# Attention's turn from batches 0 and 1 to batches 2 and 3: layer-norm statistics one tile per softmax step, the root on GpSimd, batch 3 normalised into its own buffer

## The chip, the cores and the metric

One core of one Trainium2 chip runs the whole program. The metric is the device time of one execution in microseconds (us), as a median of runs. TensorE (PE in the profile, its weight loads PEld), VectorE (DVE), ScalarE (ACT), GpSimd (POOL) and SyncE (SP, which issues most DMAs) each work through a list of their own in order, and wait for one another by semaphores.

## The reference, cut to what matters

Four sub-layers follow each other on `x` of 4 batches x 512 tokens x 512 features. The change lies in the third, the gated cross attention, and in where the router weights of the fourth are scaled.

```python
def _layernorm(x, axis=-1, eps=1e-05):
    m = jnp.mean(x, axis=axis, keepdims=True)
    v = jnp.var(x, axis=axis, keepdims=True)
    return (x - m) / jnp.sqrt(v + eps)
...
x = x + jnp.tanh(g_xattn[0]) * _L0_xattn_ref(_layernorm(x, axis=-1), fside_BxS2xS2_0, ctx_1024)
x = x + jnp.tanh(g_ffn[0]) * _L0_ffn_ref(_layernorm(x, axis=-1), L0_ffn_w_fc, L0_ffn_w_proj)
x = x + jnp.tanh(g_xattn[1]) * _L1_xattn_ref(_layernorm(x, axis=-1), ctx_1024, mask_BxS2_bf1, L1_xattn_Wq, L1_xattn_Wk, L1_xattn_Wv, L1_xattn_Wo)
x = x + jnp.tanh(g_ffn[1]) * _L1_ffn_ref(_layernorm(x, axis=-1), L1_ffn_router_w, L1_ffn_norm_w, L1_ffn_gate_w, L1_ffn_up_w, L1_ffn_down_w)
```

The attention has 16 query heads of 128 features on 8 key heads; q comes from the normalised `x`, k and v from `ctx_1024`; the masked softmax runs over 512 keys. The router of the fourth sub-layer multiplies `norm_w * (x * rsqrt(mean square))` by `router_w`.

## The kernel before, in words

`x` stays in SBUF as `xt` (`x_tok`, 16 tiles of 128 tokens x 512 features, 4 tiles per batch). Products are made in three parts: each operand is split into a high and a low half (`_hi`, `_lo`), ScalarE copying the high half out of PSUM and DVE subtracting it to get the low half.

The attention (stage C) takes the batches in two pairs (`bp` 0: batches 0 and 1, `bp` 1: batches 2 and 3). For each pair it loops over 8 groups of weights; `group` on each engine works through four heads `u` = 0 to 3: two query heads of the pair's first batch, then two of its second. Inside a head there are four **softmax steps** `i` of 128 query rows. In step `i` of head `u` TensorE makes the scores of head `u+1` (`scores`, L1826 to L1828), turns the normalised probabilities of head `u` (`turn`, L1987), and does a share of a query product or of the attended product (`attend_part`, L1994 to L1997). DVE takes the row maximum of the scores (`row_max`, L1462) and the low half of the turned probabilities (L1493); ScalarE makes their high half (L1001) and the exponentials (L974); GpSimd multiplies the exponentials by the inverse row sums (`normalize`, L686) and splits the next group's weights (`split_q`, `split_k`, `split_v`, `split_out`, L595 and L597). At the end of heads 1 and 3 `project_out` multiplies by `Wo`, and DVE adds the result to `x_tok` (L1537).

Seven of the eight groups run in a hardware loop. The last group of `bp` 0 is written out and carries the **turn to batches 2 and 3**, which need their layer norm, their transposes and the high and low halves of these. Its order is set by hand, by the table `NEXT` and by conditions on `u` and `i`:

- head 2, step 0: DVE takes the statistics of batch 2 (`next_stats`, four BN_STATS, L1137, and four aggregates, L1140), in front of the next row maximum;
- head 2, step 1: ScalarE makes the square root (`ln_std`, L808), which needs another activation table than the exponential; DVE waits for it, inverts it (L1146) and normalises four tiles into `xn` (`x_normed`, L1149);
- head 2, step 3 and end: `next_turn` on TensorE (L1876) transposes the chunks of batch 2, four of `x_normed` and two of `ctx_raw`, through three PSUM banks; ScalarE copies (`next_hi`, L898), DVE subtracts (`next_lo`, L1373). At the very end DVE takes the statistics of batch 3;
- head 3: root, inverse and normalising of batch 3 into the same `xn`, which must wait until TensorE has transposed batch 2 out of it; then its six chunks, and TensorE waits for the last low half before `project_out`.

```python
    NEXT = {2: {3: (0,), TT: (1, 2, 3, 4, 5)}, 3: {1: (0,), 2: (1,), 3: (2, 3), TT: (4, 5)}}
    ...
            for k in steps.get(i, ()):
                next_turn(nb, k, NEXT_BANKS)
    ...
                    if steps:
                        pe.wait_ge(s_cl, (nb + 1) * CN)
```

At the start of `bp` 1 DVE makes the penalties of the new masks and multiplies the router weights by `norm_w` (L1550); both were loaded by SP at the kernel's start (L515, L516). The last group of `bp` 1 prepares the router (`router=True`): there the roots are already made by GpSimd as a power of -0.5 (`inverse_root`, L691) and corrected by DVE in four dependent small operations (`root_inverse`, L1420 to L1423).

## Time and profile before

| what | value |
|---|---|
| median of 3 runs | 1636.24 us (1631.03 to 1636.88) |
| the profiled execution: its time, its span | 1635.4 us, 1633.6 us |
| mean granted TensorE clock of its span | 0.951 of full speed |
| busy in the span: PE, PEld, DVE, ACT, POOL | 1428.0, 1144.0, 1025.8, 771.0, 563.3 us |
| the turn to batches 2 and 3 in the trace | about 847 to 885 us |

Busy times are sums over stages with different limits, so they only say that TensorE is the engine to look at. A timeline row gives the start from the beginning of the span, the duration, engine and line, what is written and read, a count where equal instructions follow each other, and in brackets the idle time ahead of it with what ended it. Start to start, instructions of one engine can follow closer than their durations, since they overlap a little.

### The profile page before, as it was taken

What the parts mean: (1) busy time and instruction counts of PE and PEld (TensorE: products, weight loads), DVE (VectorE), ACT (ScalarE), POOL (GpSimd) and SP (SyncE); (2) the same over time, 40 slices, a digit from 0 to 9 for tenths busy, and PEclk for the clock granted to TensorE, in tenths of its full rate; (3) what the DMA queues carried; (4) which work ended last, traced back from release to release, by engine and by line L of the source; (5) the groups of instructions that cost most, each with busy time, mean ns of one, the idle gap of its engine ahead of it and who ended that gap; (6) DMA issues with size and microseconds to landing.
All of it is one profiled execution on the core that took longest, in us unless ns stands there. A gap on an engine that the chain in (4) does not pass through costs nothing. (4 is left out here: it accounts for less than half of the span.)

```text
span 1633.6 us, 23798 instructions
## 1 busy us (share of the span) xinstructions
PE 1428.0 (87%) x7114; PEld 1144.0 (70%) x7115; DVE 1025.8 (63%) x2190; ACT 771.0 (47%) x1452; POOL 563.3 (34%) x590
## 2 busy tenths in 40 slices
PE   1468787887999999999987999999999997299996
PEld 1246565566788888888866788888888875178885
DVE  6886867554666666666666666666666678973332
ACT  2445454454554545545453554554545544264442
POOL 1143424324323333332331323423333322145554
PEclk8579898999999999999998999999999999699999
DMA  4201000010000000001001100000100005736555
GB/s 181 103 26 39 26 13 0 1 62 33 21 13 19 32 13 32 19 30 44 19 13 51 53 14 19 32 13 20 32 13 32 0 26 193 258 78 117 107 110 77
DMA packets 56302, 81.08 MB, mean 50 GB/s; under 512 B 3440, under 2 KB 32624, under 8 KB 56256
## 3 DMA queue, kind: packets, MB, share of 16 engines
q1 hardware_dynamic: 47520, 60.07, 10.8%
q0 software_dynamic: 8736, 20.45, 7.0%
q8 instruction: 22, 0.36, 0.1%
q14 instruction: 24, 0.20, 0.0%
HBM read 61.90 MB, written 18.61 MB: 49 GB/s over the span
## 5 line engine op out<-in xcount | busy, mean ns | idle before, releaser
L686 POOL TENSOR_SCALAR probs<-probs,row_sum_inv 128x512 f32<-128x512 f32 x256 | 176.7, 697 | 461.1 <-DVE row_sum_inv L1481 461.1
L1001 ACT ACTIVATE probsT_hi<-ps 128x512 fp32r<-128x512 f32 x256 | 150.9, 590 | 242.2 <-PE ps L1987 242.1
L974 ACT ACTIVATE probs<-masked_scores,neg_max 128x512 f32<-128x512 f32 x256 | 184.8, 722 | 31.0 <-DVE neg_max L1462 29.7
L1462 DVE CUSTOM_DVE_ANT_0 masked_scores<-ps,penalty 128x512 f32<-128x512 f32 x256 | 174.8, 684 | 31.5 <-DVE x_tok L1537 14.8
L1493 DVE TENSOR_TENSOR probsT_lo<-ps,probsT_hi 128x512 fp32r<-128x512 f32 x256 | 176.6, 690 | 28.4 <-ACT probsT_hi L1001 25.0
L1987 PE MATMUL ps<-ident,probs 128*128 128x128 f32 x1024 | 153.9, 273 | 2.9 <-DVE probsT_lo L1493 2.0
L1987 PEld LDWEIGHTS ps<-ident,probs 128*128 128x128 f32 x1024 | 128.4, 142 | 37.2 <-DVE probsT_lo L1493 2.8
L1537 DVE SCALAR_TENSOR_TENSOR x_tok<-ps,y_gate,x_tok 128x512 f32<-128x512 f32 x128 | 96.0, 751 | 61.9 <-PE ps L1828 60.2
L1520 DVE TENSOR_TENSOR oT_lo<-ps,oT_hi 128x512 fp32r<-128x512 f32 x64 | 44.3, 692 | 133.5 <-ACT oT_hi L1013 133.5
L1826 PE MATMUL ps<-kT_hi,qT_hi 128*128 128x512 f32 x256 | 109.9, 429 | 6.9 <-DVE neg_max L1462 3.9
L1826 PE MATMUL ps<-xT_hi,wq_hi 128*128 128x512 f32 x256 | 111.3, 435 | 0.4 <-PE ps L1849 0.4
L1994 PE MATMUL ps<-probsT_hi,v_hi 128*128 128x512 f32 x256 | 107.6, 420 | 0.0
L1826 PE MATMUL ps<-wo_hi,oT_hi 128*128 128x512 f32 x256 | 100.2, 392 | 3.2 <-DVE ctxT_lo L1373 1.7
L1997 PE MATMUL ps<-probsT_lo,v_hi 128*128 128x512 f32 x256 | 102.1, 399 | 0.0
L1828 PE MATMUL ps<-kT_hi,qT_lo 128*128 128x512 f32 x256 | 101.3, 396 | 0.0
L1827 PE MATMUL ps<-xT_lo,wq_hi 128*128 128x512 f32 x256 | 101.1, 395 | 0.0
L1828 PE MATMUL ps<-xT_hi,wq_lo 128*128 128x512 f32 x256 | 101.0, 395 | 0.0
L1995 PE MATMUL ps<-probsT_hi,v_lo 128*128 128x512 f32 x256 | 100.6, 393 | 0.0
L1827 PE MATMUL ps<-kT_lo,qT_hi 128*128 128x512 f32 x256 | 100.6, 393 | 0.0
L1827 PE MATMUL ps<-wo_lo,oT_hi 128*128 128x512 f32 x256 | 99.9, 390 | 0.0
L1828 PE MATMUL ps<-wo_hi,oT_lo 128*128 128x512 f32 x256 | 99.7, 390 | 0.0
L643 POOL TENSOR_TENSOR relu_sq_lo<-relu_sq,relu_sq_hi 128x512 fp32r<-128x512 f32 x40 | 51.8, 1295 | 136.9 <-ACT relu_sq_hi L878 126.2
(339 smaller groups left out, 3391.4 us busy)
## 6 DMA issues: line engine op xcount, KB each, us to landing
wq_raw<-in_L_xattn_Wq SPq DMA_DIRECT2D x16, 512.0 KB, 3.3
wo_raw<-in_L_xattn_Wo SPq DMA_DIRECT2D x16, 512.0 KB, 3.3
x_tok<-in_x SPq DMA_DIRECT2D x4, 1024.0 KB, 6.3
gate_up<-in_fside_BxS2xS SPq DMA_DIRECT2D x4, 1024.0 KB, 6.1
out_y<-x_tok SPq DMA_DIRECT2D x4, 1024.0 KB, 9.3
normed_rows<-d_x_normed SPq DMA_DIRECT2D x4, 1024.0 KB, 8.1
expert_raw<-in_L_ffn_gate_w SPq DMA_DIRECT2D x8, 512.0 KB, 8.8
expert_raw<-in_L_ffn_up_w SPq DMA_DIRECT2D x8, 512.0 KB, 9.4
```

The source lines that it names most:

```text
L686: ins = G.tensor_scalar(pr[h][:, i, :], pr[h][:, i, :], rinv[h][:, i:i + 1], 1.0, ALU.mult, ALU.mult)
L974: A.activation(pr[h][:, i, :], sm[i][:, :], ACT.Exp, bias=nbias[h][:, i:i + 1], scale=-1.0, accum_out=rsum[h][:, i:i + 1]).then_inc(s_exp[ ...
L1001: A.activation(pTh[:, i, :], ps[:, 2 + i % 2, :], ACT.Copy).then_inc(s_pth, 1)
L1462: V.tensor_tensor_reduce(out=sm[i][:, :], in0=ps[:, i % 2, :], in1=pen[:, bl, :], scale=-SCALE, scalar=3.0e38, op0=ALU.add, op1=ALU.min, a ...
L1493: V.tensor_tensor(pTl[:, i, :], ps[:, 2 + i % 2, :], F32R_AS_F32(pTh[:, i, :]), ALU.subtract).then_inc(s_ptl[i % 2], 1)
L1826: T.matmul(bank, ah, bh, start=first, stop=False)
L1827: T.matmul(bank, ah, bl_, start=False, stop=False)
L1828: return T.matmul(bank, al, bh, start=False, stop=last)
L1987: mm = T.transpose(ps[:, 2 + i % 2, j * P:(j + 1) * P], pr[h][:, j, i * P:(i + 1) * P], ident[:, :])
L1994: T.matmul(ps[:, 5, :], vh[bl][:, i, :], pTh[:, i, :], start=(i == 0), stop=False)
L1995: T.matmul(ps[:, 5, :], vl[bl][:, i, :], pTh[:, i, :], start=False, stop=False)
L1997: mm = T.matmul(ps[:, 5, :], vh[bl][:, i, :], pTl[:, i, :], start=False, stop=(i == TT - 1))
```

## The change

- In the last group of `bp` 0, DVE takes one BN_STATS tile of batch 2 in each softmax step of head 0 and one of batch 3 in each step of head 1 (`mid_stats`), with the four aggregates at the end of each of these heads, and `variance + eps` of all eight tiles at the end of head 1.
- GpSimd makes the power of -0.5 after the normalising of head 2's probabilities, ahead of the split of q, k and v; DVE corrects it in head 2, step 1, ahead of the row maximum (`early_root`). ScalarE's roots (`ln_std`) go away there, and their table loads with them.
- Batch 2 is normalised two tiles at a time in steps 1 and 2 of head 2, batch 3 at the end of head 2 into `xn_last` (`x_normed_last`), a new buffer at the end of stage C's memory.
- The loads of `norm_w` and `router_w` move from the kernel's start to behind the first two stores of `x` in `bp` 1, since their place is now shared with `xn_last`; the scaling by `norm_w` moves from the start of `bp` 1 to the end of head 0 of its last group. The constants of the semaphore chains follow.

```diff
     wvl = buf(pc, "wv_lo", [P, CT, DH], FP32R)
+    xn_last = buf(pc, "x_normed_last", [P, TT, D], FP32)
...
-        sp.dma_start(nw_raw[:, :], norm_w.partition_broadcast(NE)).then_inc(s_din, 16)
-        sp.dma_start(rw_raw[:, :], router_w).then_inc(s_din, 16)
...
                 for b in range(2):
                     store_x(b)
+                sp.wait_ge(s_ct, B * CN)
+                sp.dma_start(nw_raw[:, :], norm_w.partition_broadcast(NE)).then_inc(s_din, 16)
+                sp.dma_start(rw_raw[:, :], router_w).then_inc(s_din, 16)
...
             normalize(n0 + 2, 0)
+            if last:
+                inverse_root(0, early_rstd[:, 2 * TT:], early_x[:, :], 2 * TT)
...
-                if steps and u == 3:
-                    ln_std(LN_C + nb)
...
-                    if steps and u == 2 and i == 1:
-                        ln_std(LN_C + nb)
...
+        def mid_stats(b, j):
+            ins = V.bn_stats(stats[:, j, :], xt[:, b * TT + j, :])
+            if j == TT - 1:
+                early_sums(b, ins)
+
+        def mid_apply(b, tiles_):
+            for j in tiles_:
+                n = b * TT + j
+                ins = V.tensor_scalar((xn_last if b == B - 1 else xn)[:, j, :], xt[:, n, :], early_mv[:, n, 0:1],
+                                      early_rstd[:, n:n + 1], ALU.subtract, ALU.mult)
+            if j == TT - 1:
+                ins.then_inc(s_cxn, 1)
...
                 for i in range(TT):
+                    if following is not None and u == 2 and i == 1:
+                        early_root(following, 2 * TT, 0)
                     if more_s:
                         row_max(n + 1, i, 1 - h, ((u + 1) // 2) % 2)
...
-                    if steps and u == 2 and i == 0:
-                        next_stats(nb)
-                    if steps and i == (1 if u == 2 else 0):
-                        next_norm(nb)
+                    if following is not None and u < 2:
+                        mid_stats(following + u, i)
+                    if steps and u == 2 and i in (1, 2):
+                        mid_apply(nb, (2 * i - 2, 2 * i - 1))
...
                     inverse_sum(n + 1, TT - 1, 1 - h)
+                if following is not None and u == 1:
+                    early_variance(following, 2 * TT)
+                if following is not None and u == 2:
+                    mid_apply(following + 1, range(TT))
+                if router and u == 0:
+                    dve.wait_ge(s_din, 32)
+                    V.tensor_tensor(rw_raw[:, :], rw_raw[:, :], nw_raw[:, :], ALU.mult).then_inc(s_rws, 1)
...
-                if steps and u == 2:
-                    next_stats(nb + 1)
...
-                dve.wait_ge(s_din, 32)
-                V.tensor_tensor(rw_raw[:, :], rw_raw[:, :], nw_raw[:, :], ALU.mult).then_inc(s_rws, 1)
...
-                src = xn[:, j, k * P:(k + 1) * P] if k < DT else ctx_raw[:, b % 2, j, (k - DT) * P:(k - DT + 1) * P]
+                src = (xn_last if b == B - 1 else xn)[:, j, k * P:(k + 1) * P] if k < DT else ctx_raw[:, b % 2, j, (k - DT) * P:(k - DT + 1) * P]
```

Line numbers shift a little with the new code: L1462, L1493 and L1481 of before are L1475, L1508 and L1494 of the change. `ISA masked_scores` is the row maximum, `probsT_lo` the low half of the turned probabilities, `row_sum_inv` the inverse row sum. On DVE, head 1, from its third step to the output projection's additions, there stands before:

```order
L1462 ISA masked_scores,neg_max<-ps,penalty 128x512
L1462 ISA neg_max 128x1
L1493 TENSOR_TENSOR probsT_lo<-ps,probsT_hi 128x512
L1481 RECIPROCAL row_sum_inv<-row_sum 128x1
L1462 ISA masked_scores,neg_max<-ps,penalty 128x512
L1462 ISA neg_max 128x1
L1493 TENSOR_TENSOR probsT_lo<-ps,probsT_hi 128x512
L1481 RECIPROCAL row_sum_inv<-row_sum 128x1 x2
L1520 TENSOR_TENSOR oT_lo<-ps,oT_hi 128x512
```

and in the change:

```order
L1475 ISA masked_scores,neg_max<-ps,penalty 128x512
L1475 ISA neg_max 128x1
L1508 TENSOR_TENSOR probsT_lo<-ps,probsT_hi 128x512
L1494 RECIPROCAL row_sum_inv<-row_sum 128x1
L1446 BN_STATS stats<-x_tok 128x6
L1475 ISA masked_scores,neg_max<-ps,penalty 128x512
L1475 ISA neg_max 128x1
L1508 TENSOR_TENSOR probsT_lo<-ps,probsT_hi 128x512
L1494 RECIPROCAL row_sum_inv<-row_sum 128x1
L1446 BN_STATS stats<-x_tok 128x6
L1428 BN_AGGR early_mean_var<-stats 128x2 x4
L1494 RECIPROCAL row_sum_inv<-row_sum 128x1
```

One statistics tile now stands behind the low half of every step, and so ahead of the next step's row maximum; the aggregates stand at the end. Head 0 gets the same for batch 2.

On DVE, head 2, from its first step on, there stands before:

```order
L1462 ISA masked_scores,neg_max<-ps,penalty 128x512
L1462 ISA neg_max 128x1
L1493 TENSOR_TENSOR probsT_lo<-ps,probsT_hi 128x512
L1137 BN_STATS stats<-x_tok 128x6 x4
L1140 BN_AGGR mean_var<-stats 128x2 x4
L1462 ISA masked_scores,neg_max<-ps,penalty 128x512
L1462 ISA neg_max 128x1
L1493 TENSOR_TENSOR probsT_lo<-ps,probsT_hi 128x512
L1481 RECIPROCAL row_sum_inv<-row_sum 128x1
L1146 RECIPROCAL rstd<-std 128x4
L1149 TENSOR_SCALAR x_normed<-x_tok,mean_var,rstd 128x512 x4
L1462 ISA masked_scores,neg_max<-ps,penalty 128x512
```

and in the change, from the same place behind the first low half:

```order
L1420 TENSOR_TENSOR mean_var<-early_rstd 128x8
L1421 TENSOR_TENSOR mean_var<-mean_var,early_variance 128x8
L1422 TENSOR_SCALAR mean_var<-mean_var 128x8
L1423 TENSOR_TENSOR early_rstd<-early_rstd,mean_var 128x8
L1475 ISA masked_scores,neg_max<-ps,penalty 128x512
L1475 ISA neg_max 128x1
L1508 TENSOR_TENSOR probsT_lo<-ps,probsT_hi 128x512
L1494 RECIPROCAL row_sum_inv<-row_sum 128x1
L1453 TENSOR_SCALAR x_normed<-x_tok,early_mean_var,early_rstd 128x512 x2
L1475 ISA masked_scores,neg_max<-ps,penalty 128x512
L1475 ISA neg_max 128x1
L1508 TENSOR_TENSOR probsT_lo<-ps,probsT_hi 128x512
```

The four small corrections stand where eight statistics instructions stood, and the normalising of batch 2 is cut in two, its second half behind the third step's low half.

On DVE, from the end of head 2 into head 3, there stands before:

```order
L1520 TENSOR_TENSOR oT_lo<-ps,oT_hi 128x512
L1373 TENSOR_TENSOR xT_lo<-ps,xT_hi 128x512 x3
L1373 TENSOR_TENSOR ctxT_lo<-ps,ctxT_hi 128x512 x2
L1137 BN_STATS stats<-x_tok 128x6 x4
L1140 BN_AGGR mean_var<-stats 128x2 x4
L1493 TENSOR_TENSOR probsT_lo<-ps,probsT_hi 128x512
L1146 RECIPROCAL rstd<-std 128x4
L1149 TENSOR_SCALAR x_normed<-x_tok,mean_var,rstd 128x512 x4
L1493 TENSOR_TENSOR probsT_lo<-ps,probsT_hi 128x512
```

and in the change:

```order
L1453 TENSOR_SCALAR x_normed_last<-x_tok,early_mean_var,early_rstd 128x512 x4
L1542 TENSOR_TENSOR oT_lo<-ps,oT_hi 128x512
L1373 TENSOR_TENSOR xT_lo<-ps,xT_hi 128x512 x3
L1373 TENSOR_TENSOR ctxT_lo<-ps,ctxT_hi 128x512 x2
L1508 TENSOR_TENSOR probsT_lo<-ps,probsT_hi 128x512 x2
```

Batch 3's normalising moves from head 3 to the front of head 2's `oT_lo`, and its statistics leave this place.

## Rows read from the trace of the kernel before

**Rows 1.** Busy time by stage. Columns: stretch, its length, PE, PEld, DVE, ACT, POOL busy, granted clock, DMA.

```profile
846.90:850.50 3.60, 3.58 (x22) 2.79 (x20) 3.08 (x6) 1.89 (x4) 0.99 (x2) 1.00 0.00 0
850.50:854.50 4.00, 1.35 (x7) 0.98 (x7) 3.11 (x11) 1.35 (x3) 0.52 (x1) 1.00 0.00 2
854.50:857.80 3.30, 0.04 (x1) 0.00 (x0) 2.10 (x6) 2.81 (x4) 0.17 (x1) 0.56 0.00 0
857.80:861.60 3.80, 3.75 (x11) 3.17 (x12) 3.20 (x9) 2.56 (x6) 1.39 (x2) 0.50 0.00 0
...
874.20:878.80 4.60, 4.51 (x18) 4.12 (x19) 2.02 (x4) 1.57 (x3) 0.00 (x0) 0.50 0.01 4
```

**Rows 2.** Waits of TensorE, 846.9 to 885 us: total, times, longest.

```profile
PE ps L1826 <- DVE neg_max L1462: 2.7, 1, 2.7
```

**Rows 3.** Timeline of TensorE in the turn, heads 2 and 3.

```profile
857.85 1.12 PE L1876 MATMUL ps<-ident,x_normed 128*128 128x128 f32 x4 [3.30 <-DVE x_normed L1149]
...
865.17 1.16 PE L1876 MATMUL ps<-ident,ctx_raw 128*128 128x128 f32 x8 [0.79 <-DVE xT_lo L1373]
...
874.29 1.11 PE L1876 MATMUL ps<-ident,x_normed 128*128 128x128 f32 x4 [7.08 <-DVE x_normed L1149]
...
884.68 0.50 PE L1826 MATMUL ps<-wo_hi,oT_hi 128*128 128x512 f32 x1 [1.74 <-DVE ctxT_lo L1373]
```

**Rows 4.** Timeline of DVE, head 2.

```profile
848.10 0.69 DVE L1462 CUSTOM_DVE_ANT_0 masked_scores<-ps,penalty 128x512 f32<-128x512 f32 x1 [0.22 <-DVE x_tok L1537]
...
849.48 2.46 DVE L1137 BATCH_NORM_STATS2 stats<-x_tok 128x6 f32<-128x512 f32 x4
...
852.39 0.69 DVE L1462 CUSTOM_DVE_ANT_0 masked_scores<-ps,penalty 128x512 f32<-128x512 f32 x1
...
855.66 0.18 DVE L1146 RECIPROCAL rstd<-std 128x4 f32<-128x4 f32 x1 [1.90 <-ACT std L808]
855.88 1.91 DVE L1149 TENSOR_SCALAR x_normed<-x_tok,mean_var,rstd 128x512 f32<-128x512 f32 x4
...
863.73 0.69 DVE L1520 TENSOR_TENSOR oT_lo<-ps,oT_hi 128x512 fp32r<-128x512 f32 x1 [1.94 <-ACT oT_hi L1013]
```

**Rows 5.** Timeline of TensorE in head 1: first score, last attended product.

```profile
831.08 0.48 PE L1826 MATMUL ps<-kT_hi,qT_hi 128*128 128x512 f32 x1
...
838.43 0.40 PE L1997 MATMUL ps<-probsT_lo,v_hi 128*128 128x512 f32 x1
```

**Rows 6.** Timeline of DVE in head 1, from head 0's last instruction on.

```profile
831.56 0.69 DVE L1520 TENSOR_TENSOR oT_lo<-ps,oT_hi 128x512 fp32r<-128x512 f32 x1 [3.48 <-ACT oT_hi L1013]
...
832.76 0.68 DVE L1462 CUSTOM_DVE_ANT_0 masked_scores<-ps,penalty 128x512 f32<-128x512 f32 x1
...
837.54 0.69 DVE L1493 TENSOR_TENSOR probsT_lo<-ps,probsT_hi 128x512 fp32r<-128x512 f32 x1
```

**Rows 7.** Timeline of DVE, roots corrected in the last group of batches 2 and 3.

```profile
1333.49 0.62 DVE L1421 TENSOR_TENSOR mean_var<-mean_var,early_variance 128x4 f32<-128x4 f32 x1
...
1373.09 0.17 DVE L1420 TENSOR_TENSOR mean_var<-early_rstd 128x8 f32<-128x8 f32 x1 [0.66 <-POOL early_rstd L691]
...
1373.90 2.26 DVE L1441 TENSOR_SCALAR d_x_normed<-x_tok,early_mean_var,early_rstd 128x512 f32<-128x512 f32 x4
```

**Rows 8.** Timeline of POOL: head 3's last normalising, and work beside those roots.

```profile
861.99 0.70 POOL L686 TENSOR_SCALAR probs<-probs,row_sum_inv 128x512 f32<-128x512 f32 x1 [0.57 <-DVE row_sum_inv L1481]
...
1333.41 1.37 POOL L686 TENSOR_SCALAR probs<-probs,row_sum_inv 128x512 f32<-128x512 f32 x2 [0.76 <-DVE row_sum_inv L1481]
...
1371.42 1.64 POOL L691 TENSOR_TENSOR early_rstd<-early_variance,exponent 128x8 f32<-128x8 f32 x1 [16.99 <-DVE early_variance L1432]
```

**Rows 9.** Timeline of DVE: the router scaling, and waits in the two places it concerns.

```profile
894.55 0.68 DVE L1550 TENSOR_TENSOR router_raw<-router_raw,norm_raw 8x512 f32<-8x512 f32 x1
...
898.07 0.69 DVE L1472 TENSOR_TENSOR v_lo<-ps,v_hi 128x512 fp32r<-128x512 f32 x1 [1.63 <-ACT v_hi L985]
...
1326.45 0.69 DVE L1520 TENSOR_TENSOR oT_lo<-ps,oT_hi 128x512 fp32r<-128x512 f32 x1 [1.22 <-ACT oT_hi L1013]
```

More of the change, by code:

```diff
@@ L469, in flamingo_gated_kernel @@
     block = persistent.enter_context(nc.Block())
-    LN_B, LN_C, LN_D = 0, B, 2 * B
+    LN_B, LN_C, LN_D = 0, B, B + 3
     CN = DT + CT
@@ L1373, in next_lo, with penalties @@
             V.tensor_tensor(lo, ps[:, bank, :], F32R_AS_F32(hi), ALU.subtract).then_inc(s_cl, 1)
-        def penalties(bp):
-            ch = Chain(dve, c_dve, C_BASE + 4 * (bp + 1) + 2 * bp)
+        def penalties(bp, base):
+            ch = Chain(dve, c_dve, base)
             dve.wait_ge(s_min, bp * 32 + 32)
@@ L1405, in _ @@
                 next_lo(b, k, FIRST_BANKS[(b * CN + k) % 2])
-        penalties(0)
+        penalties(0, C_BASE + 4)
         iteration(B, False, True, False)
         dve.wait_ge(s_bdone, LEAD + B)
-        base = C_BASE + 12
+        base = C_BASE + 6
         rc = Chain(dve, c_dve, base)
@@ L1432, in early_variance, with early_root @@
             V.tensor_scalar(early_x[:, 0:n], early_mv[:, b * TT:b * TT + n, 1], LN_EPS, None, ALU.add).then_inc(s_var, 1)
-        def early_root(b, n):
+        def early_root(b, n, root):
             root_inverse(early_rstd[:, b * TT:b * TT + n], early_x[:, 0:n],
-                         mv[:, :, :].rearrange("p j c -> p (j c)")[:, 0:n], b + 1)
+                         mv[:, :, :].rearrange("p j c -> p (j c)")[:, 0:n], root)
         def early_apply(b):
@@ L1497, in group @@
                     if router and u == 3 and i == 0:
-                        early_root(1, TT)
+                        early_root(1, TT, 2)
                     if router and u == 3 and i in (1, 2):
                         V.bn_stats(late_stats[:, i - 1, :], xt[:, 2 * TT + i - 1, :])
-                    if steps and u == 2 and i == 0:
-                        next_stats(nb)
-                    if steps and i == (1 if u == 2 else 0):
-                        next_norm(nb)
+                    if following is not None and u < 2:
+                        mid_stats(following + u, i)
+                    if steps and u == 2 and i in (1, 2):
+                        mid_apply(nb, (2 * i - 2, 2 * i - 1))
                     for k in steps.get(i, ()):
@@ L1512, in group @@
                 if router and u == 1:
-                    early_root(0, TT)
+                    early_root(0, TT, 1)
                 if router and u in (1, 3):
@@ L1547, in _ @@
             if bp:
-                penalties(1)
-                dve.wait_ge(s_din, 32)
-                V.tensor_tensor(rw_raw[:, :], rw_raw[:, :], nw_raw[:, :], ALU.mult).then_inc(s_rws, 1)
+                penalties(1, base + rc.n)
+                rc.base += 2
+                base += 2
             lo_q(n0, 0, bank=0)
@@ L1594, in _ @@
         router_lo(1, (0, 1))
-        early_root(2, 2 * TT)
+        early_root(2, 2 * TT, 3)
         early_apply(2)
```

## The prediction

> **What bounds the kernel now.** I read the page first: TensorE is busy in most of the span, so a gain has to come from time in which it stands or runs at its lower clock. Then the busy time by stage, around the place of the change. Up to 850.5 us TensorE is busy all the time at full clock (1.00, the 2.4 GHz level); from there to about 885 us it is not [rows 1]: 1.35 us of work in 4.00, next to nothing in 3.30, and then two stretches, of 3.80 and 4.60 us, in which it is busy but the granted clock is 0.50, the 1.2 GHz level. Both follow idle time: in the first case the clock fell during the 3.30 us (0.56 granted there), after another wait shortly before. Next the waits of TensorE in this stretch: 2.7 us for a row maximum [rows 2], and two for `x_normed`, which the timeline shows with their places [rows 3]: the first turned chunk of batch 2 starts at 857.85 after 3.30 us, the context chunks of batch 2 at 865.17, the first chunk of batch 3 at 874.29 after 7.08 us, the output projection at 884.68 after 1.74 us. On DVE [rows 4] the cause stands: four statistics of 2.46 us ahead of the second row maximum, a wait of 1.90 us for ScalarE's root, four normalisings of 1.91 us; the same once more for batch 3. So the turn is bound by a chain through DVE and ScalarE, and TensorE is what waits.
>
> **The change, part by part.** All terms are in us on TensorE's way to the output projection at 884.68; plus is longer.
>
> *Head 0, statistics of batch 2: 0.* Four tiles take 2.46 and the aggregates with their waits 852.39 - 849.48 - 2.46 = 0.45 [rows 4], together 2.9. DVE waits 3.48 ahead of head 0's `oT_lo` [rows 6], so what stands ahead of that wait ended at 828.1 and ends at 831.0 at the latest; the scores of head 1, which need the low half of the keys, start at 831.08 [rows 5]. The cover is that wait: without it the 2.9 would lie on the path.
>
> *Head 1, statistics of batch 3: +1.2.* From the first row maximum (832.76) to the start of the last low half (837.54) are 4.78 [rows 6], for seven instructions of 128x512. A statistics tile of that width takes 2.46 / 4 = 0.61; at 0.61 each the seven are 4.27, so 0.5 of waits can be filled. Three tiles come ahead of that last half: 3 x 0.61 - 0.5 = 1.3 later. It ended at 838.23 and TensorE's last attended product used it at 838.43 [rows 5], so 0.2 is free: +1.1 at least, +1.8 if no wait is filled. I take 1.2, close to the lower end, since the waits are there. Queries, projection and head 2 all move by this. The aggregates behind it and `variance + eps` stand ahead of `oT_lo`, which is wanted only after the queries that TensorE makes between.
>
> *Root on GpSimd: 0.* Eight columns take 1.64 [rows 8]. The variance is there about 841 (the last low half, 838.23 + 1.3, then a tile and aggregates, 0.61 + 0.45), the root is used about 850.5 (848.10 + 1.2 + 1.38), so some 7 are to spare. The split of q, k and v behind it moves by 1.6 at most and is wanted only for batch 2. If that cover went, head 2's second row maximum would wait for the root.
>
> *Head 2, up to the first turned chunk of batch 2: -2.9.* Before: from the first row maximum, 848.10, to 857.85, 9.75 [rows 3, 4]. Now: first row maximum and low half, 849.48 - 848.10 = 1.38; four dependent corrections, 1373.90 - 1373.09 = 0.81 [rows 7]; row maximum, low half, two normalisings, and the same again: four instructions at 4.78 / 7 = 0.68 are 2.72, four normalisings 1.91. Together 6.82. The statistics and the wait of 1.90 leave this chain, ScalarE's table loads with them. What can add to it: one correction of 0.62 instead of the usual 0.16 or so began while GpSimd normalised probabilities [rows 7, 8]. Two such meetings would add 1.0; I take none, as in head 2 GpSimd's normalisings are released by inverse sums that stand behind the corrections.
>
> *From there to the context chunks: 0.* Before 7.32, 857.85 to 865.17. Two things could change it. The clock: TensorE still stands, by the terms above, about 2.5 to 3 ahead of the first chunk, close to the 2.7 and 3.30 of before, so by the nearest rows the clock falls again and the 3.80 at 0.50 stay [rows 1]; if it does not fall, up to half of that goes, -1.9. And batch 3's normalising, 1.91, now stands ahead of `oT_lo`, where DVE waited 1.94 [rows 4]; if that wait were gone, +1.9.
>
> *From the context chunks to the first chunk of batch 3: -7.1.* The 7.08 of [rows 3] is the wait for batch 3's normalised tiles, whose statistics, root and normalising all stood behind batch 2's last low half. In the change they are done two heads and one head earlier, in a buffer that does not wait for batch 2's turning. The 2.0 of turning that are left of the 9.12 stay. Late next is the three-bank round of chunk, copy and low half, which is in the following term.
>
> *From there to the projection: -1.4.* Before 10.39. Of it 4.60 ran at 0.50 [rows 1]. Without the 7.08 ahead there is no cause for that; at full clock 2.3 could go. TensorE was busy 4.51 of the 4.60, so most of it should; but each chunk also passes ScalarE and DVE, whose speed does not change. Ends 0 and -2.3, taken above the middle.
>
> *The router's scaling: +0.1.* It takes 0.68. At 894.55 nothing is gained, as `v_lo` behind it waits 1.63 [rows 9]. In the last group it stands ahead of a wait of 1.22, which hides it except for the low half of the keys: 0 to +0.6. The two small loads leave SP's start, where what follows them is wanted much later, and come ahead of one group's weights, which are used half a group later: 0.
>
> **Sum:** 1.2 - 2.9 + 0 - 7.1 - 1.4 + 0.1 = **-10.1**. The profiled execution took 1635.4, so 1625.3 for it; the median shown is 0.84 above it, so 1636.24 - 10.1 = **1626.1 us**. The best ends together are 1.1 - 2.9 - 1.9 - 7.1 - 2.3 = -13.1 (1623.1), the worst 1.8 - 1.9 + 1.9 - 7.1 + 0.6 = -4.7 (1631.5).
>
> **The rivals.**
>
> *Only batch 3's wait goes.* Head 2's chain is no shorter than its 9.75, because corrections, halved normalisings and row maxima now alternate with GpSimd's and ScalarE's work, and the last 10.39 keep their length because copies and low halves set it. Then 1.2 - 7.1 + 0.1 = -5.8: 1630.4. For it: DVE is busy 3.11 of 4.00 us there already [rows 1]. Against: a wait of 1.90 does leave. Chance 0.18.
>
> *The port.* GpSimd's normalising of head 3's probabilities is pushed back by eight DVE normalisings and the corrections, which like it read and write SBUF alone. Price: at worst 2 x 1.91 + 0.81 = 4.6, of which the time from the last normalising (861.99 + 0.70 [rows 8]) to its use behind the context chunks (865.17 and some 1.0 for their turning [rows 3]) hides 3.4: +1.2, so -8.9: 1627.4. It decides only if GpSimd gets no turn between the two halves. What the trace shows is DVE waiting for GpSimd, 0.62 for 0.16 beside a normalising [rows 7, 8]. The Trainium skill, page "SBUF — State Buffer", section "Who interferes with whom", has the pair of ports that these two engines share as an exclusive lock, in which whichever engine comes second is blocked for the whole instruction; by that rule GpSimd would wait for DVE as well. The row agrees for the one direction. Chance 0.08.
>
> *Slower than before.* The DVE-bound head 1 lets TensorE stand often enough that its clock falls there, and it stays at 0.50 through queries, projection and the start of head 2. TensorE's work from 838.4 to 850.5, 12.1, then takes twice as long, and the 1.4 of the last term stays too: -10.1 + 12.1 + 1.4 = +3.4: 1639.6, more if it lasts into the last projection. It decides once the clock is below about 0.55 there. Against: waits of 2.7 in [rows 2] began from a clock of 1.00 and the clock fell only with the next wait; here they add up to little over 1. Chance 0.04.
>
> **How the numbers follow.** The forecast has the remaining 0.70. 0.5% of the time, about what a measurement of this kernel can tell from no change, is 8.2. Faster by more: 0.64 of the forecast's 0.70 and half of the port's 0.08, 0.68. Within: 0.06, the other 0.04, the first rival's 0.18, 0.01 of the last: 0.29. Slower: 0.03. The range goes from 1622.0 (the best ends, and 1.1 for the scatter of the runs) to 1630.6, which takes in the first rival.
>
> **What would show it.** Right: no wait for `x_normed` near 7 us, `x_normed_last` finished before the context chunks; ScalarE without table loads in heads 2 and 3; head 1's last attended product about 1.2 later with a wait for `probsT_lo`; the second row maximum of head 2 about 2.2 after the first instead of 4.3; a clock of 1.00 from batch 3's first chunk on. Wrong: a wait of several us for a correction or for batch 2's first chunk, a normalising of GpSimd that TensorE waits for, a clock of 0.50 in head 1 or 3, or DVE's wait ahead of head 2's `oT_lo` gone with the low halves late.

## The result and the profile after

| | before | the change |
|---|---|---|
| median of 8 runs each | 1636.12 us (1631.03 to 1641.23) | 1625.87 us (1622.14 to 1628.51) |
| ratio, 95% interval | | 0.9938 [0.9923, 0.9954] |
| the profiled execution: time, span | 1635.4, 1633.6 us | 1627.28, 1625.5 us |
| mean granted TensorE clock of the span | 0.951 | 0.948 |

The change is faster: by 10.2 us in the medians, by 8.1 in the two profiled spans. The interval of the ratio, -12.6 to -7.5, holds both, so a cause has to be read in the trace, not in the medians.

As the measure serves the **stretch** from the start of head 0's `oT_lo` on DVE to the first product of the output projection behind head 3. It took 53.12 (831.56 [rows 6] to 884.68 [rows 3]) and takes 44.71 now: 8.4 less. What lies ahead of it and behind it, where few edits of this study change anything, took 827.8 to 834.7 and 748.0 to 751.7 in the twelve profiled executions. So one span says nothing about 2 us; the stretch repeats far better (44.42 in a second profile of the change, below).

The waits of TensorE in the change, 831 to 880 us (total, times, longest):

```profile
PE ps L1896 <- DVE x_normed L1453: 3.1, 1, 3.1
PE ps L1846 <- DVE ctxT_lo L1373: 1.7, 1, 1.7
...
PE ps L1846 <- DVE neg_max L1475: 0.8, 1, 0.8
PE ps L2017 <- DVE probsT_lo L1508: 0.4, 1, 0.4
```

The 7.1 for batch 3 is gone and the 2.7 for a row maximum is 0.8 [rows 2]; the wait for batch 2 is still 3.1. TensorE's timeline, head 1's last attended product and then the places of [rows 3]:

```profile
839.57 0.50 PE L2017 MATMUL ps<-probsT_lo,v_hi 128*128 128x512 f32 x1 [0.40 <-DVE probsT_lo L1508]
...
856.99 1.11 PE L1896 MATMUL ps<-ident,x_normed 128*128 128x128 f32 x4 [3.12 <-DVE x_normed L1453]
...
865.20 1.16 PE L1896 MATMUL ps<-ident,ctx_raw 128*128 128x128 f32 x8 [0.79 <-DVE xT_lo L1373]
867.07 0.60 PE L1896 MATMUL ps<-ident,x_normed_last 128*128 128x128 f32 x4
...
876.20 0.50 PE L1846 MATMUL ps<-wo_hi,oT_hi 128*128 128x512 f32 x1 [1.74 <-DVE ctxT_lo L1373]
```

Batch 3's first chunk now follows the context chunks by 1.87 without a wait; a chunk takes 0.60 there, at full clock, and 1.11 at 856.99, at half. Busy time by stage says where the clock was low (columns as in [rows 1]):

```profile
850.50:854.50 4.00, 2.63 (x15) 1.80 (x14) 3.67 (x12) 2.20 (x6) 0.79 (x1) 1.00 0.00 0
854.50:857.80 3.30, 0.81 (x5) 0.81 (x5) 3.30 (x9) 1.52 (x4) 0.79 (x1) 0.73 0.00 0
857.80:861.60 3.80, 3.80 (x11) 3.03 (x10) 3.11 (x8) 1.07 (x3) 1.49 (x2) 0.50 0.02 4
861.60:867.30 5.70, 4.91 (x35) 4.18 (x35) 3.55 (x7) 3.50 (x7) 0.00 (x0) 0.89 0.00 0
867.30:876.00 8.70, 6.41 (x44) 5.29 (x42) 7.28 (x12) 5.51 (x11) 0.00 (x0) 1.00 0.00 1
```

Head 3 runs at 1.00, where [rows 1] had a second stretch at 0.50. The first one is still there: the clock falls in the wait of 3.12 (0.73 granted in the second row) and is low into the fourth row. DVE in heads 1 and 2:

```profile
831.49 0.69 DVE L1542 TENSOR_TENSOR oT_lo<-ps,oT_hi 128x512 fp32r<-128x512 f32 x1 [3.06 <-ACT oT_hi L1013]
...
838.83 0.68 DVE L1508 TENSOR_TENSOR probsT_lo<-ps,probsT_hi 128x512 fp32r<-128x512 f32 x1
...
849.36 0.69 DVE L1475 CUSTOM_DVE_ANT_0 masked_scores<-ps,penalty 128x512 f32<-128x512 f32 x1 [0.23 <-DVE x_tok L1557]
...
850.74 0.16 DVE L1420 TENSOR_TENSOR mean_var<-early_rstd 128x8 f32<-128x8 f32 x1
...
851.73 0.69 DVE L1475 CUSTOM_DVE_ANT_0 masked_scores<-ps,penalty 128x512 f32<-128x512 f32 x1 [0.23 <-DVE early_rstd L1423]
...
853.02 1.36 DVE L1453 TENSOR_SCALAR x_normed<-x_tok,early_mean_var,early_rstd 128x512 f32<-128x512 f32 x2
854.30 0.67 DVE L1475 CUSTOM_DVE_ANT_0 masked_scores<-ps,penalty 128x512 f32<-128x512 f32 x1
...
855.58 1.36 DVE L1453 TENSOR_SCALAR x_normed<-x_tok,early_mean_var,early_rstd 128x512 f32<-128x512 f32 x2
856.86 0.67 DVE L1475 CUSTOM_DVE_ANT_0 masked_scores<-ps,penalty 128x512 f32<-128x512 f32 x1
...
859.58 2.27 DVE L1453 TENSOR_SCALAR x_normed_last<-x_tok,early_mean_var,early_rstd 128x512 f32<-128x512 f32 x4
863.76 0.69 DVE L1542 TENSOR_TENSOR oT_lo<-ps,oT_hi 128x512 fp32r<-128x512 f32 x1 [1.91 <-ACT oT_hi L1013]
```

The second row maximum follows the first by 2.37 instead of 4.29 [rows 4], and from there DVE stands no more until batch 2 is normalised. But a pair of normalisings takes 1.36 and four take 2.27, where four took 1.91 [rows 4]. GpSimd's rows say what stands beside them:

```profile
841.65 1.68 POOL L693 TENSOR_TENSOR early_rstd<-early_variance,exponent 128x8 f32<-128x8 f32 x1
...
853.31 0.79 POOL L688 TENSOR_SCALAR probs<-probs,row_sum_inv 128x512 f32<-128x512 f32 x1 [3.79 <-DVE row_sum_inv L1494]
855.86 0.79 POOL L688 TENSOR_SCALAR probs<-probs,row_sum_inv 128x512 f32<-128x512 f32 x1 [1.76 <-DVE row_sum_inv L1494]
...
859.87 0.80 POOL L688 TENSOR_SCALAR probs<-probs,row_sum_inv 128x512 f32<-128x512 f32 x1 [0.76 <-DVE row_sum_inv L1494]
```

Each pair has one of GpSimd's normalisings beside it, and so have the four; these take 0.79 or 0.80 instead of 0.70 [rows 8].

### The profile page after: what moved, and what is told of

It is laid out like the page before. It is cut to its first block and busy times, and to the rows that moved or that the text cites. A ratio compares the mean times of both kernels' runs of the same rounds, so it can differ in the third digit from the quotient of the medians.

```text
span 1625.5 us, 23788 instructions
## 1 busy us (share of the span) xinstructions
PE 1428.1 (88%) x7106; PEld 1144.4 (70%) x7115; DVE 1022.8 (63%) x2193; ACT 765.3 (47%) x1446; POOL 565.8 (35%) x591
## 5 line engine op out<-in xcount | busy, mean ns | idle before, releaser
L1475 DVE CUSTOM_DVE_ANT_0 masked_scores<-ps,penalty 128x512 f32<-128x512 f32 x256 | 174.8, 683 | 31.4 <-DVE x_tok L1557 14.8
L1508 DVE TENSOR_TENSOR probsT_lo<-ps,probsT_hi 128x512 fp32r<-128x512 f32 x256 | 176.4, 690 | 26.4 <-ACT probsT_hi L1003 23.2
```

The source lines that it names most:

```text
L1475: V.tensor_tensor_reduce(out=sm[i][:, :], in0=ps[:, i % 2, :], in1=pen[:, bl, :], scale=-SCALE, scalar=3.0e38, op0=ALU.add, op1=ALU.min, a ...
L1508: V.tensor_tensor(pTl[:, i, :], ps[:, 2 + i % 2, :], F32R_AS_F32(pTh[:, i, :]), ALU.subtract).then_inc(s_ptl[i % 2], 1)
```

## The experiments

All steps are in us from the profile, counted as the prediction's terms are: head 1's last attended product from head 0's `oT_lo`; from head 2's first row maximum to batch 2's first chunk; to its context chunks; to batch 3's first chunk; to the projection.

| kernel | head 1 | row max. to chunk | to context | to batch 3 | to projection | stretch |
|---|---|---|---|---|---|---|
| before | 6.87 | 9.75 | 7.32 | 9.12 | 10.39 | 53.12 |
| the change | 8.08 | 7.63 | 8.21 | 1.87 | 9.13 | 44.71 |
| change_again | 8.08 | 7.64 | 7.88 | 1.88 | 9.15 | 44.42 |
| batch3_alone | 8.07 | 9.66 | 8.36 | 1.87 | 9.15 | 46.91 |
| batch2_alone | 6.89 | 7.63 | 7.13 | 9.11 | 10.27 | 50.69 |
| shared_buffer | 8.08 | 7.64 | 7.77 | 5.07 | 8.23 | 46.58 |
| eight_in_head1 | 10.59 | 7.65 | 7.76 | 1.88 | 9.15 | 48.27 |
| stats3_in_wait | 6.86 | 7.64 | 7.06 | 1.87 | 9.14 | 42.24 |
| sums_behind | 8.07 | 6.83 | 6.95 | 1.87 | 9.15 | 42.64 |
| fed_clock | 8.07 | 7.65 | 6.20 | 1.87 | 9.15 | 42.74 |
| all_three | 6.88 | 6.82 | 5.90 | 1.87 | 9.15 | 40.29 |
| early_all | 6.87 | 3.37 | 6.26 | 1.87 | 9.16 | 37.19 |

The diffs are against the changed kernel, cut to the lines that matter.

**batch3_alone.** Batch 3 as in the change; batch 2's statistics, ScalarE's root and the four normalisings in head 2, as before.

```diff
-                    if following is not None and u < 2:
-                        mid_stats(following + u, i)
-                    if steps and u == 2 and i in (1, 2):
-                        mid_apply(nb, (2 * i - 2, 2 * i - 1))
+                    if following is not None and u == 1:
+                        mid_stats(following + 1, i)
+                    if steps and u == 2 and i == 0:
+                        norm_stats(rc, nb * TT)
+                    if steps and u == 2 and i == 1:
+                        norm_apply(rc, nb * TT, LN_C + nb + 1, s_cxn)
...
                 if following is not None and u == 2:
+                    early_root(following + 1, TT, 0)
                     mid_apply(following + 1, range(TT))
```

> Only batch 3's part of the change: its statistics in head 1, its root on GpSimd, its own buffer; batch 2 as before (statistics in head 2, root on ScalarE). The measure is the stretch from the start of head 0's oT_lo on DVE to the first output-projection product of head 3 on TensorE: 53.1 us before, 44.7 in the change. Theory: nearly all of the gain is batch 3's wait, and the batch 2 part gives only about 1 net; expected +1.2 for head 1 and -8.5 from the context chunks on, so 45.8 to 46.6. Rival: the two batches' parts are worth about half each; expected about 49.

Measured: 1629.67 us (10 runs; before 1636.34 in 19), ratio 0.997 [0.9952, 0.9988]; stretch 46.91, 6.2 less than before. TensorE's waits in it, those for head 2:

```profile
PE ps L1899 <- DVE x_normed L1151: 3.2, 1, 3.2
PE ps L1849 <- DVE neg_max L1477: 2.7, 1, 2.7
PE ps L1899 <- DVE xT_lo L1375: 1.9, 1, 1.9
```

Head 2's two waits of before are back, and head 1's +1.2 stays: that cost belongs to batch 3's part. The stretch lies 0.3 above the range that I expected, because the step to the context chunks is longer, 8.36 instead of 7.32. Here the corrections and batch 3's four normalisings run on until `oT_lo`, which no longer waits:

```profile
863.68 0.68 DVE L1545 TENSOR_TENSOR oT_lo<-ps,oT_hi 128x512 fp32r<-128x512 f32 x1
```

Before it waited 1.94 [rows 4]. Batch 2's low halves behind it come later, and TensorE's wait for `xT_lo` is 1.9 instead of 0.79 [rows 3].

**batch2_alone.** The other half: batch 2 as in the change, batch 3 as before.

```diff
-                    if following is not None and u < 2:
-                        mid_stats(following + u, i)
+                    if following is not None and u == 0:
+                        mid_stats(following, i)
+                    if steps and u == 3 and i == 0:
+                        dve.wait_ge(s_ct, (nb - 1) * CN + DT)
+                        norm_apply(rc, nb * TT, LN_C + nb, s_cxn)
...
-                if following is not None and u == 2:
-                    mid_apply(following + 1, range(TT))
...
+                if steps and u == 2:
+                    norm_stats(rc, (nb + 1) * TT)
```

> Only batch 2's part: statistics in head 0, root on GpSimd, normalised in two halves in head 2; batch 3 as before (statistics at the end of head 2, root on ScalarE, normalised in head 3 into the shared buffer). Theory: the chain to batch 2's first chunk falls from 9.75 to 7.6, part of it given back by a longer stretch at half clock; the 7 us wait for batch 3 stays; the stretch of 53.1 becomes 51 to 52, nothing that timing can tell. Rival (half each): about 49.

Measured: 1634.41 us (10 runs), ratio 0.9993 [0.9979, 1.0007], so the time alone can't tell it from before; stretch 50.69, 2.4 less.

```profile
PE ps L1901 <- DVE x_normed L1455: 3.1, 1, 3.1
...
PE ps L1851 <- DVE neg_max L1477: 0.7, 1, 0.7
```

Head 2 has the change's waits, and batch 3's steps are as before (9.11 and 10.27). The stretch is 0.3 below the range that I expected: the step to the context chunks did not give part of the gain back (7.13, 7.32 before). The two parts together, 6.2 + 2.4 = 8.6, come close to the 8.4 of the change, and batch 3's is the larger by far. But they don't add up cause by cause: in the step to the context chunks batch3_alone loses 1.0 through DVE's order, and the change 0.9 through the clock, as the next section shows.

**shared_buffer.** Statistics and roots as in the change, but batch 3 normalised into `xn`, in head 3, as soon as batch 2 has been turned out of it.

```diff
-                ins = V.tensor_scalar((xn_last if b == B - 1 else xn)[:, j, :], xt[:, n, :], early_mv[:, n, 0:1],
+                ins = V.tensor_scalar(xn[:, j, :], xt[:, n, :], early_mv[:, n, 0:1],
...
+                    if steps and u == 3 and i == 0:
+                        dve.wait_ge(s_ct, (nb - 1) * CN + DT)
+                        mid_apply(nb, range(TT))
...
-                if following is not None and u == 2:
-                    mid_apply(following + 1, range(TT))
```

> The change without the buffer of its own: batch 3's statistics and root early, but its four normalisings in head 3, step 0, after batch 2 has been turned out of the one buffer. Theory: the buffer is worth the time by which the normalising moves: DVE can begin only behind head 3's first low half (about 868.3 in the trace of the change) and takes 1.9, so batch 3's first chunk comes near 870.2 instead of 867.07 and the stretch is 44.7 + 2.5 to 3.2 = 47.2 to 47.9. Rival: early statistics alone do it, and TensorE has enough other work: 44.7 to 45.2.

Measured: stretch 46.58, 1628.89 us in its one run. The step to batch 3's chunk is 3.2 longer, as the theory had it (the waits for `x_normed` are 6.1 in two instead of 3.1), but 0.9 of that comes back before the projection. The rows behind batch 3's chunk, first the change's and then this run's, say where:

```profile
868.43 0.66 PE L2007 MATMUL ps<-ident,probs 128*128 128x128 f32 x4 [0.76 <-DVE probsT_lo L1508]
...
871.34 0.60 PE L2008 MATMUL ps<-ident,probs 128*128 128x128 f32 x4
```

In the change TensorE waits 0.76 there for a low half; here that half is done by the time that the later chunk is turned, and the row follows the chunk by 0.49 instead of 1.36. So the buffer of its own is worth about 2.3 of the change's gain in that part of the program (13.30 against 11.00 from the context chunks on), less than expected; the statistics and the root moved ahead are worth the other 6.2 (19.51 before to 13.30).

**eight_in_head1.** Both batches' statistics in head 1, two tiles in each step, none in head 0.

```diff
-                    if following is not None and u < 2:
-                        mid_stats(following + u, i)
+                    if following is not None and u == 1:
+                        for j in (2 * i, 2 * i + 1):
+                            mid_stats(following + j // TT, j % TT)
```

> All eight statistics in head 1, two per step, none in head 0. Theory: DVE is the bound there and each tile ahead of the last low half costs its 0.61 beyond 0.7 of room: 6 x 0.61 - 0.7 = 3.0 instead of 1.1, so head 1's last attended product about 1.8 later than in the change and the stretch 46.5, clock 1.00 in head 1. Rival (the one that forecast a slower kernel): TensorE then waits enough for its clock to fall in head 1 or in the queries behind it; granted clock below 0.8 between head 1 and the end of its projection, stretch 50 or more.

Measured: head 1's last product another 2.5 later, stretch 48.27, and the stretches of head 1's end and of the queries and projection behind it show a clock under 1.00:

```profile
838.00:843.00 5.00, 2.54 (x9) 1.26 (x8) 4.74 (x16) 2.11 (x5) 0.75 (x2) 0.96 0.00 0
843.00:848.00 5.00, 5.00 (x16) 3.98 (x17) 2.19 (x9) 1.01 (x2) 3.28 (x4) 0.70 0.01 2
```

Neither theory has it whole: the delay of head 1 is larger than expected, the clock does fall (0.70), and the stretch lies between the two. Part of the larger delay are batch 2's aggregates, which the theory left out: with their waits they put the next row maximum off by 0.6 (838.38 to 838.98). From head 1's last product to head 2's first row maximum are 11.24 instead of the change's 9.79, at the lower clock. So the mechanism of the rival "slower than before" begins with twice the statistics in head 1; with the change's four tiles the clock is 1.00 in both stretches.

**stats3_in_wait.** Batch 3's statistics moved from head 1 into head 0's wait ahead of `oT_lo`.

```diff
-                    if following is not None and u < 2:
-                        mid_stats(following + u, i)
+                    if following is not None and u == 0:
+                        mid_stats(following, i)
...
+                if following is not None and u == 0:
+                    for j in range(TT):
+                        mid_stats(following + 1, j)
                 dve.wait_ge(s_oh, n + 1)
```

> Batch 3's four statistics and its aggregates go from head 1's steps into the wait of DVE ahead of head 0's oT_lo (3.06 us are left of it in the change; the work takes 2.46 + 0.45). Theory: what head 1 costs is those tiles alone, so its last attended product comes 1.1 to 1.2 earlier and the stretch of 44.7 becomes 43.5. Rival: the wait of 3.06 was needed by ScalarE or TensorE in some way, oT_lo comes later by about as much, and the stretch stays at 44.7.

Measured: 1625.44 us in its run (before 1632.81 beside it). DVE ahead of head 0's end:

```profile
826.54 2.46 DVE L1446 BATCH_NORM_STATS2 stats<-x_tok 128x6 f32<-128x512 f32 x4
...
829.76 0.69 DVE L1545 TENSOR_TENSOR oT_lo<-ps,oT_hi 128x512 fp32r<-128x512 f32 x1 [0.34 <-ACT oT_hi L1013]
```

The wait of 3.06 is now 0.34, filled with the four tiles and their aggregates, and head 1 takes 6.86 again, as before the change. So the 1.2 was the statistics' own. Most of the rest by which the stretch is shorter, 1.15, stands in the step to the context chunks (7.06), the one with the low clock; whether this edit has a part in that is not shown.

**sums_behind.** Batch 2's pairs of normalisings stand ahead of the inverse sum that releases GpSimd's, batch 3's four likewise, so that they meet none.

```diff
+                    if steps and u == 2 and i in (1, 2):
+                        mid_apply(nb, (2 * i - 2, 2 * i - 1))
                     if more_s and i:
...
-                    if steps and u == 2 and i in (1, 2):
-                        mid_apply(nb, (2 * i - 2, 2 * i - 1))
```

> In head 2 the inverse row sums, which release GpSimd's normalisings, come behind DVE's normalisings of batches 2 and 3 instead of ahead of them. Theory (the port): a pair of DVE normalisings takes 1.36 instead of 0.96 because a GpSimd normalising runs beside it; with the order turned round the pairs take 0.96 each and batch 3's four 1.91 instead of 2.27, and the chain from head 2's first row maximum to batch 2's first chunk falls from 7.63 to about 6.8. GpSimd's last normalising for head 3 comes about 2 later, still ahead of its use. Rival: the pairs are longer for another reason and stay at 1.36; 7.6.

Measured: 6.83 to the first chunk instead of 7.63; 1623.71 us in its run. DVE's normalisings:

```profile
849.27 1.00 DVE L1453 TENSOR_SCALAR x_normed<-x_tok,early_mean_var,early_rstd 128x512 f32<-128x512 f32 x2
...
851.46 0.99 DVE L1453 TENSOR_SCALAR x_normed<-x_tok,early_mean_var,early_rstd 128x512 f32<-128x512 f32 x2
...
855.09 1.91 DVE L1453 TENSOR_SCALAR x_normed_last<-x_tok,early_mean_var,early_rstd 128x512 f32<-128x512 f32 x4
```

The pairs lose 0.73 together and the four go back to 1.91; GpSimd's four beside them take 0.69 each again. The same instructions on the same data, only not at the same time: the loss was the meeting. The Trainium skill, page "SBUF — State Buffer", section "Who interferes with whom", calls the ports that the two engines share an exclusive lock: whichever instruction issues first has them for its whole length, and the other is blocked. The rows agree that the two engines hold each other up (DVE lost 0.36 and GpSimd 0.1 a meeting), but no meeting cost DVE the whole 0.69 of GpSimd's instruction. The stretch is 2.1 shorter than the change's; what goes beyond these 0.8 stands in the step to the context chunks (6.95), the one with the low clock.

**fed_clock.** Twelve more products in front of batch 2's first chunk, into a PSUM bank where their result is overwritten unread, to keep TensorE at work while it would wait.

```diff
+                    if steps and u == 2 and i == TT - 1:
+                        for _ in range(4):
+                            three(ps[:, 4, :], qh[1][:, 0:P], ql[1][:, 0:P], kh[1][:, :], kl[1][:, :], True, True)
```

> TensorE gets 12 products of 128x512 in three parts (2.8 us), written into the free bank ahead of batch 2's first chunk, while it waits for that chunk; their result is overwritten. Theory (the clock): from batch 2's first chunk on, the half clock lasted longer than before and cost what the shorter chain had gained; with the products the granted clock stays at 1.00 and the 8.21 from the first chunk to the context chunks become 6.0 to 6.6; the stretch 42.5 to 43.1. Rival: that part is bound by ScalarE's copies and DVE's low halves whatever the clock: 8.0 or more, stretch 44.5 or more (a little worse, as the products may end late).

Measured: 1626.91 us in its run; the step to the context chunks 6.20, and the clock by stage:

```profile
854.50:857.80 3.30, 2.93 (x14) 2.09 (x14) 3.30 (x8) 1.30 (x3) 1.13 (x2) 1.00 0.00 0
857.80:861.60 3.80, 3.80 (x22) 3.26 (x23) 3.11 (x8) 1.73 (x4) 1.50 (x2) 1.00 0.02 4
861.60:867.30 5.70, 3.45 (x29) 2.89 (x28) 5.46 (x11) 4.24 (x9) 0.00 (x0) 1.00 0.00 0
```

It stays at 1.00, and the first chunk starts no later than in the change (7.65). So the lower clock costs 2.0 in the change's profile (8.21 to 6.20). Idle time was turned into work that gives nothing but the clock.

**all_three.** The last three edits at once, with nine products to feed, ahead of batch 2's first chunk (the expectation names batch 3's). The wait in head 0 that is filled is the one ahead of `oT_lo`; it ends with ScalarE's `oT_hi`, and no table load stands there.

> The change with three edits at once: batch 3's statistics in head 0's wait for the table load, batch 2's pairs of normalisings behind the softmax step's sums so that GpSimd's stand beside none of them, and nine feeding products in front of batch 3's first chunk. Theory (the three costs are separate: 1.2 in head 1, 0.8 in the pairs, 0.9 to 2.0 at the lower clock): head 1's last product at +6.9, first row maximum at +16.5, 6.8 to batch 2's chunk, 6.0 to 6.6 to the context chunks, 11.0 to the output projection: 40.3 to 41.0 for the stretch, 12 to 13 under the kernel before and about 4 under the change. Rival: the costs overlap, what one edit saves is waited for by the next, and the stretch comes out at 42.2 to 42.7, as with each edit alone. Times: theory 1622 to 1624 as a median, rival 1625.

Measured: 1623.62 us (6 runs; before 1634.32 in 11), ratio 0.9931 [0.9909, 0.9953]; stretch 40.29. Each saving is there in its own step (1.2, 0.8, and 2.3 for the clock), so they are separate costs. In the times it can't be told from the change itself.

**early_all.** Nothing of batch 2's way in head 2: both statistics in head 0, root ahead of head 2's normalising, batch 2 normalised behind head 1's `oT_lo` and between the additions of the output projection, the last group's splits of q, k and v behind head 3's normalising.

```diff
                 if following is not None and u == 1:
+                    early_root(following, 2 * TT, 0)
+                    mid_apply(following, (0, 1))
...
+                        if following is not None and u == 1 and j < 3:
+                            mid_apply(following + j // 2, ((2, 3, 0)[j],))
```

> The two batches' statistics both in head 0, the root before head 2, batch 2's normalising behind head 1's oT_lo and between the output projection's additions, and the last group's splits behind head 3's normalising, so that nothing of batch 2's path stands between head 2's first row maximum and its chunk but the softmax step. Theory: the way from that row maximum to batch 2's chunk falls from 7.6 to 4.3 to 5.0, the clock is not lowered, so the way to the context chunks is 6.0 to 6.6, and the stretch is about 38 to 39, 14 to 15 under the kernel before. Rival: what VectorE does behind oT_lo and between the additions puts off the split of q and head 2's first row maximum by 1 to 2, batch 2's transposes wait for the last normalisings instead, and the stretch is 40 to 41, no better than the three edits together.

Measured: 1621.05 us (6 runs), ratio 0.9917 [0.9899, 0.9936], stretch 37.19, better than expected. DVE in head 2:

```profile
848.78 0.69 DVE L1479 CUSTOM_DVE_ANT_0 masked_scores<-ps,penalty 128x512 f32<-128x512 f32 x1 [0.22 <-DVE x_tok L1562]
...
850.17 0.68 DVE L1479 CUSTOM_DVE_ANT_0 masked_scores<-ps,penalty 128x512 f32<-128x512 f32 x1
...
855.55 1.45 DVE L1457 TENSOR_SCALAR x_normed_last<-x_tok,early_mean_var,early_rstd 128x512 f32<-128x512 f32 x3
```

The row maxima follow each other by 1.39, the first row maximum is not put off (16.53 behind head 0's `oT_lo`, 16.54 before), and the chunk comes 3.37 behind it without a wait. Late next is batch 3: its last three tiles stand ahead of `oT_lo` and of batch 2's low halves, and TensorE waits 1.6 for `xT_lo`.

**change_again.** The change, unaltered, beside the last two.

> The change itself, unaltered, beside the two others on the same chip. If the reading of its trace holds for other executions, the stretch is 43 to 45 (44.7 where the clock falls as it did, 42.7 where it does not), ctx chunks to output projection 11.0, and the median 8 to 11 under the kernel before.

Measured: 1624.76 us (6 runs), ratio 0.994 [0.992, 0.996], stretch 44.42. Only the step that holds the low clock differs from the first profile (7.88 for 8.21). Against it early_all has 7.2 less in the stretch and 3.7 less in the median; the intervals of the two overlap, so that it is the faster of the two rests on the trace.

## Why the prediction came out, step by step

The forecast of 1626.1 lies 0.2 from the median, and that it is so close is luck: the stretch of the profiled pair gives -8.4, where the terms that lie in it add up to -10.2. Two terms were off by 1.7 together; the rest of the median's -10.2 lies outside the stretch and has no cause that the trace shows.

- *Head 0, 0:* holds, but not by the cover that I named. From head 0's first row maximum to its `oT_lo` are 12.38 (12.40 before), with TensorE never waiting. I put the 2.9 into the wait of 3.48 ahead of `oT_lo`, and that is still 3.06, so it paid only 0.4. Head 0's row maxima followed each other by 1.53, 1.82 and 1.85 before, with DVE idle in between, and do so by 1.82, 1.90 and 1.86 with a tile in each step: most of the work filled gaps inside the steps.
- *Head 1, +1.2:* +1.21. In head 1 there are few such gaps: from the first row maximum to the last low half were 4.78 [rows 6] and are 6.13 (832.70 to 838.83), 1.35 more for three tiles of about 0.6. stats3_in_wait took this term out whole.
- *Root, 0:* the row at 841.65 takes 1.68 and its result is used at 850.74. The three table loads of 1.28 that ScalarE made between 853 and 869 are gone.
- *Head 2 to batch 2's first chunk, -2.9:* -2.1. **This is one of the two mis-sized terms.** I wrote that of meetings with GpSimd "I take none", since its normalisings are released behind the corrections. That is right for the corrections, 0.16 or 0.17 each, but the halved normalisings stand right behind the inverse sums that release GpSimd's, and I priced them at the 1.91 of four alone. Each pair took 0.36 more; without the meetings sums_behind has 6.83, my 6.82, in which 0.18 more for the corrections and their wait and some 0.2 less for the steps cancel.
- *To the context chunks, 0:* +0.9. **This is the other.** I took the 3.80 at 0.50 to stay as they were, but they became more. The six microseconds from batch 2's first chunk on, before, in the change and in batch3_alone (columns as in [rows 1]):

```profile
857.85:863.85 6.00, 6.00 (x25) 5.07 (x26) 3.46 (x11) 3.31 (x8) 2.08 (x3) 0.68 0.00 0
...
856.99:862.99 6.00, 6.00 (x17) 4.82 (x18) 4.17 (x10) 1.29 (x3) 1.49 (x2) 0.51 0.01 3
...
856.75:862.75 6.00, 6.00 (x26) 5.12 (x27) 5.26 (x16) 3.36 (x8) 2.08 (x3) 0.68 0.00 0
```

  A clock of 0.68 is 3.8 us at half clock, one of 0.51 is 5.9; half of the 2.1 more is 1.05. The low spell as a whole was about as long as before. It only began later: 2.9 ahead of the chunk before (0.56 over the 3.30 of [rows 1]) and 1.0 ahead of it in the change (0.73 over its 3.30 is 1.8 at half clock, 0.8 of it behind the chunk). So less of it fell into the wait, and more on work. fed_clock and all_three show the clock as the cause: 6.20 and 5.90 at 1.00. The other fear, that batch 3's normalising eats DVE's wait ahead of `oT_lo`, did not come true in the change (1.91 of 1.94 left), where TensorE at half clock was late as well. It did where the clock was low for no longer than before, as in batch3_alone, or not at all, as in fed_clock: there TensorE waits 1.9 and 1.5 for `xT_lo`.
- *To batch 3's chunk, -7.1, and on, -1.4:* -7.25 and -1.26. batch2_alone brings both back, batch3_alone keeps both.
- *The router's scaling, +0.1:* 0. The wait of 1.22 ahead of that head's `oT_lo` [rows 9] is 0.64 now, so the multiplication was paid out of it:

```profile
1312.42 0.66 DVE L1530 TENSOR_TENSOR router_raw<-router_raw,norm_raw 8x512 f32<-8x512 f32 x1
...
1317.92 0.69 DVE L1542 TENSOR_TENSOR oT_lo<-ps,oT_hi 128x512 fp32r<-128x512 f32 x1 [0.64 <-ACT oT_hi L1013]
```

Of the rivals, "only batch 3's wait goes" falls: batch2_alone shows 2.4 of head 2's own. "The port" named the right pair of engines, but the wrong victim: it had GpSimd pushed back and TensorE waiting for that, while the loss was DVE's. "Slower than before" did not begin, and eight_in_head1 shows how near its start is. Left open is what decides when in a wait the clock falls: behind the same 7.63 or 7.64 and the same wait of 3.1, the step to the context chunks took 8.21, 7.88, 7.77 and 7.06 (the change, change_again, shared_buffer, stats3_in_wait). The first two are the same program, so a part of what single runs differ by in that step is not their edits'.

## What to carry to other kernels

Moving work off a waiting engine's path pays by the wait that ends last in that stage, here 7.1 for batch 3; but the new place has a price, too, which depends on the step it goes into: a step whose length another engine sets takes a tile for nothing, one that DVE itself fills takes it at most of its cost (here 1.2 for three tiles of 0.6). When two engines' elementwise work on SBUF is put side by side, price it by rows in which they run together, not alone, and look whether swapping two instructions keeps them apart. And a wait left in place can cost more than its length: where the clock falls in it, that is paid in the next stage, here 2.0.

## What the hardware showed that I had not expected

- Two DVE normalisings (128x512 each) took 1.36 with one of GpSimd's beside them and 1.00 apart; GpSimd's took 0.79 and 0.69. DVE's statistics tiles beside GpSimd's normalisings of head 1 took 0.67, as long as without one beside them (0.69).
- The clock fell in a wait of 2.3 in sums_behind (0.71 granted in 850.5 to 854.5), as in the 3.1 of the change, and after it TensorE ran at half clock for several us although busy all the time. But not every such wait lowered it: it was still 1.00 behind the 2.7 for a row maximum in the kernel before [rows 1, 2], and it stayed at 1.00 through and behind the wait of 3.03 for batch 3 in shared_buffer (868.0 to 879.1). The length of a wait alone does not say whether the clock falls.
